# Weight chunks in four buffers, with loads and VectorE's maxima moved a chunk ahead

## The diff under test

Chunks 2, 3 and 6 get other homes: chunk 2 the space of the raw query weights, chunks 3 and 6 the rows `xn` of the first layer norm. The loads of chunks 2 and 3 wait for the last use of that space, and the later ones for chunks that GpSimd finishes earlier than before; their places in SyncE's order move accordingly. Constants get four slots in place of two. VectorE now takes chunks 2 and 3 in tile 0, 4 and 5 in tile 1, 6 in tile 2 and 7 in tile 3; GpSimd keeps its order. In tiles 0 and 1 VectorE's second `lower_q` moves behind the second chunk. Since chunk 6 lies in the rows that `normalize2(0)` writes, ScalarE waits there for GpSimd to finish the first half of chunk 6.

```diff
+        chunk_home = [hid[:, 0, :], hid[:, 1, :], flat(wq_raw), flat(xn[:]), hid[:, 0, :], hid[:, 1, :],
+                      flat(xn[:]), hid[:, 0, :]]
-        WQ_AT = {0: (2,), 1: (3, 4), 2: (5,), 3: (6,), 4: (7,)}
+        WQ_AT = {0: (2, 3), 1: (4, 5), 2: (6,), 3: (7,)}
+        POOL_WQ_AT = {0: (2,), 1: (3, 4), 2: (5,), 3: (6,), 4: (7,)}
             def load_chunk(c, hf):
-                at_least(sp, wchunk_q, 2 * (c - 2) + hf + 1)
+                if c == 2:
+                    sp.wait_ge(wq_lo_ready, 2)
+                elif c == 3:
+                    sp.wait_ge(t1_done, TILES)
+                elif c > 3:
+                    sp.wait_ge(wchunk_q, 2 * {4: 0, 5: 1, 6: 3, 7: 4}[c] + hf + 1)
...
             place_values()
+            load_chunk(2, 0)
+            load_chunk(2, 1)
             place_b()
-            for c in range(WCHUNKS):
+            for hf in range(2):
+                load_chunk(4, hf)
+                transpose_chunk(0, hf)
+            load_chunk(3, 0)
+            load_chunk(3, 1)
+            load_bias(2)
+            for hf in range(2):
+                load_chunk(5, hf)
+                transpose_chunk(1, hf)
+            load_bias(3)
+            for hf in range(2):
+                transpose_chunk(2, hf)
+            load_bias(4)
+            for hf in range(2):
+                load_chunk(6, hf)
+                transpose_chunk(3, hf)
+            load_bias(5)
+            for hf in range(2):
+                load_chunk(7, hf)
+                transpose_chunk(4, hf)
+            load_bias(6)
+            for c in range(5, WCHUNKS):
                 for hf in range(2):
-                    if c + 2 < WCHUNKS:
-                        load_chunk(c + 2, hf)
                     transpose_chunk(c, hf)
...
             def normalize2(t):
                 act.wait_ge(ln2_scales, t // 2 + 1)
+                if t == 0:
+                    act.wait_ge(wchunk_q, 2 * 6 + 1)
...
             def scale_weights(c):
-                at_least(dve, wchunk_q, 2 * (c - 1))
+                at_least(dve, wchunk_q, 2 * (c - HS + 1))
...
                 for c in more_chunks:
                     weight_maxima(c, 0)
-                for g in Q_AT.get(t, ()):
+                late_q = Q_AT.get(t, ())
+                for g in late_q[:1]:
                     lower_q(1, g, Q_BANKS[g % 2])
                 for c in more_chunks:
                     weight_maxima(c, 1)
                     scale_weights(c)
+                for g in late_q[1:]:
+                    lower_q(1, g, Q_BANKS[g % 2])
```

More of the change, by code:

```diff
@@ L61, in xattn_ffn @@
     NB, XB = F // BLOCK, D // BLOCK
+    HS = 4
     B_FC, B_PROJ, B_OUT, BS = 0, F // D, F // D + 1, F // D + 2
@@ L137, in xattn_ffn @@
         ham = sb("ham", [P, NB], F32)
-        hmag = sb("hmag", [P, 2, NB], F32)
+        hmag = sb("hmag", [P, HS, NB], F32)
         raw_fc = wfc_t[:].rearrange("p f a b -> p (f a b)").bitcast(F32).rearrange("p (r d) -> p r d", r=2 * DC)
@@ L149, in xattn_ffn, with flat @@
         b_terms = b_stage[:, 2:4, :].rearrange("p k n -> p (k n)").bitcast(BF16)[:, 0:3 * P].rearrange("p (k n) -> p k n", n=P)
+        def flat(ap):
+            return ap.rearrange("p a b -> p (a b)")
+        chunk_home = [hid[:, 0, :], hid[:, 1, :], flat(wq_raw), flat(xn[:]), hid[:, 0, :], hid[:, 1, :],
+                      flat(xn[:]), hid[:, 0, :]]
         q_lo = [q_lo_first[:], wq_lo[:].rearrange("p t (g n) -> p g t n", n=P)]
@@ L202, in xattn_ffn @@
         x2_ready = sem("x2_ready")
-        wchunk_loaded = [[sem(f"wchunk_loaded{i}_{hf}") for hf in range(2)] for i in range(2)]
+        wchunk_loaded = [[sem(f"wchunk_loaded{c}_{hf}") for hf in range(2)] for c in range(WCHUNKS)]
         wchunk_amax, wchunk_exp, wchunk_mag = sem("wchunk_amax"), sem("wchunk_exp"), sem("wchunk_mag")
@@ L280, in load_chunk @@
                     src = w_fc[first:first + F // D // 2 * P, :].rearrange("(r p) d -> p r d", p=P)
-                    dst = hid[:, c % 2, half].rearrange("p (r d) -> p r d", r=WCH // 2)
+                    dst = chunk_home[c][:, half].rearrange("p (r d) -> p r d", r=WCH // 2)
                 else:
                     r = c - WCHUNKS // 2
-                    src, dst = w_proj[r * P:(r + 1) * P, half], hid[:, c % 2, half]
-                sp.dma_start(dst, src).then_inc(wchunk_loaded[c % 2][hf], 16)
+                    src, dst = w_proj[r * P:(r + 1) * P, half], chunk_home[c][:, half]
+                sp.dma_start(dst, src).then_inc(wchunk_loaded[c][hf], 16)
             def transpose_chunk(c, hf):
@@ L384, in quantize_weights @@
                     half = slice(hf * (F // 2), (hf + 1) * (F // 2))
-                    w = by_block(hid[:, c % 2, half], NB // 2)
-                    magic = spread(hmag[:, c % 2, hf * (NB // 2):(hf + 1) * (NB // 2)], NB // 2, BLOCK)
+                    w = by_block(chunk_home[c][:, half], NB // 2)
+                    magic = spread(hmag[:, c % HS, hf * (NB // 2):(hf + 1) * (NB // 2)], NB // 2, BLOCK)
                     nc.gpsimd.tensor_tensor(w, w, magic, ALU.add).then_inc(wchunk_sum, 1)
@@ L448, in _ @@
                     quantize_x(i)
-                for c in WQ_AT.get(t, ()):
+                for c in POOL_WQ_AT.get(t, ()):
                     quantize_weights(c)
@@ L705, in weight_maxima @@
                 half = slice(hf * (F // 2), (hf + 1) * (F // 2))
-                dve.wait_ge(wchunk_loaded[c % 2][hf], 16 * (c // 2 + 1))
+                dve.wait_ge(wchunk_loaded[c][hf], 16)
                 at_least(dve, wchunk_mag, c)
                 nc.vector.tensor_reduce(w_maxima(c)[:, hf * (NB // 2):(hf + 1) * (NB // 2)],
-                                        by_block(hid[:, c % 2, half], NB // 2),
+                                        by_block(chunk_home[c][:, half], NB // 2),
                                         AX_X, ALU.max, apply_absolute_value=True).then_inc(wchunk_amax, 1)
@@ L717, in scale_weights @@
                 dve.wait_ge(wchunk_exp, c + 1)
-                at_least(dve, wchunk_q, 2 * (c - 1))
-                nc.vector.tensor_scalar(hmag[:, c % 2, :], w_maxima(c), TINY, MAGIC,
+                at_least(dve, wchunk_q, 2 * (c - HS + 1))
+                nc.vector.tensor_scalar(hmag[:, c % HS, :], w_maxima(c), TINY, MAGIC,
                                         ALU.max, ALU.mult).then_inc(wchunk_mag, 1)
```

## The program it belongs to

```
x = x + cross_attention(layernorm(x), ctx)        # 16 heads of 32, 77 keys, bias of 16 x 2048 x 77 per batch
def lowprec_linear(x, w, b):                      # x and w rounded in blocks of 32 along K
    # per block: e = floor(log2(max|v|)); v = round(v / 2**(e-3)) * 2**(e-3)
    return einsum('bsk,nk->bsn', block_quant(x), block_quant(w)) + b
x = x + lowprec_linear(gelu(lowprec_linear(layernorm(x), w_fc, b_fc)), w_proj, b_proj)
# x: 4 x 2048 x 512, w_fc: 2048 x 512, w_proj: 512 x 2048
```

## Baseline

| | |
|---|---|
| median of 3 runs | 206.15 us (205.49 to 216.28) |
| profiled execution, its time | 203.88 us |
| its span on the slowest core | 201.7 us |
| PE busy | 180.9 us (90%) |
| DVE (VectorE) busy | 151.3 us (75%) |
| POOL (GpSimd) busy | 132.4 us (66%) |
| ACT (ScalarE) busy | 96.8 us (48%) |
| POOL idle ahead of the first pass on a chunk (L387), released by VectorE's `hmag` | 11.0 us |
| chain that ended last: DMA `hid<-w_proj` | 3% of the span |

### Profiler output for the unedited kernel

One profiled execution on the slowest core, in us unless ns is written; L12 is line 12 of the kernel. 1 busy time (PEld: TensorE's weight loads), 2 busy tenths in 40 slices (PEclk: granted clock), 3 DMA queues, 4 the chain that ended last, 5 costly groups with the idle time before them and its releaser, 6 DMA issues.

```text
span 201.7 us, 4084 instructions; the slowest of 8 cores (198.0 to 201.7 us)
## 1 busy us (share of the span) xinstructions
PE 180.9 (90%) x1100; PEld 127.7 (63%) x1100; DVE 151.3 (75%) x270; ACT 96.8 (48%) x245; POOL 132.4 (66%) x129
## 2 busy tenths in 40 slices
PE   5959999888979995998799899989976999999993
PEld 5959848766878794987588877754423444444451
DVE  1679896599497695897996945885898988877831
ACT  2025411858663383658566879235615255143140
POOL 6450617798995997899889346444496967846440
PEclk9997999999999999999999999999999999999999
DMA  6899999249999799979903600022225153362521
GB/s 144 265 268 334 307 310 291 77 113 220 276 354 211 222 193 196 291 189 251 225 6 63 44 0 5 0 53 56 49 57 104 27 129 69 92 156 52 156 96 60
DMA packets 42544, 30.30 MB, mean 150 GB/s; under 512 B 33778, under 2 KB 34844, under 8 KB 42524
## 3 DMA queue, kind: packets, MB, share of 16 engines
q1 hardware_dynamic: 42255, 30.00, 59.9%
q10 hardware_dynamic: 269, 0.06, 0.1%
HBM read 19.91 MB, written 2.12 MB: 109 GB/s over the span
## 4 chain that ended last, share of the span: by engine, by line
PE 51%; issue 14%; DVE 12%; POOL 7%; ACT 6%; DMA 5%; ACTq 2%; DVEq 1%; SPq 0%; POOLq 0%
PE psum L1035 12%; PE psum L1010 11%; PE psum L965 4%; POOL hid L387 4%; DMA hid<-w_proj 3%; ACT prob L494 3%; PE psum L954 2%; PE psum L1056 2%; POOL hq L390 2%; PE psum L922 2%; PE psum L929 2%; PE psum L925 2%; DMA x_all<-x 2%; ACTq L559 2%; PE psum L1064 2%
## 5 line engine op out<-in xcount | busy, mean ns | idle before, releaser
L387 POOL TENSOR_TENSOR hid<-hid,hmag 128x1024 f32<-128x1024 f32 x16 | 30.6, 1915 | 11.0 <-DVE hmag L719 11.0
L461 POOL TENSOR_TENSOR hq<-hid,hmag 128x512 bf16<-128x512 f32 x24 | 24.8, 1048 | 18.7 <-DVE hid L779 18.7
L494 ACT ACTIVATE prob<-prob,nmx 128x77 f32<-128x77 f32 x128 | 34.0, 350 | 4.4 <-issue 4.0
L390 POOL TENSOR_TENSOR hq<-hid,hmag 128x1024 bf16<-128x1024 f32 x16 | 30.7, 1916 | 2.3
L524 ACT ACTIVATE psum<-psum 128x512 f32<-128x512 f32 x32 | 18.6, 584 | 27.8 <-PE psum L1010 27.7
L1010 PE MATMUL psum<-wfc_t,xn 128*128 128x512 bf16 x128 | 30.3, 380 | 0.0
L1035 PE MATMUL psum<-wpj_t,prob 128*128 128x512 bf16 x128 | 29.1, 379 | 0.0
L1035 PEld LDWEIGHTS psum<-wpj_t,prob 128*128 128x128 bf16 x128 | 12.5, 98 | 14.8
L965 PE MATMUL psum<-pairs 124*128 124x66 f32 (+1 forms) x160 | 20.7, 271 | 1.2 <-ACT pairs L502 1.1
L965 PEld LDWEIGHTS psum<-pairs 124*128 124x128 f32 x160 | 19.4, 191 | 2.2 <-issue 2.0
L1010 PEld LDWEIGHTS psum<-wfc_t,xn 128*128 128x128 bf16 x128 | 11.5, 98 | 13.6 <-issue 2.3
(11 more groups left out here) (115 smaller groups left out, 353.7 us busy)
## 6 DMA issues: line engine op xcount, KB each, us to landing
bias_in<-bias SPq DMA_DIRECT2D x8, 616.0 KB, 5.9
hid<-w_fc SPq DMA_DIRECT2D x8, 512.0 KB, 10.0
hid<-w_proj SPq DMA_DIRECT2D x8, 512.0 KB, 5.1
x_all<-x SPq DMA_DIRECT2D x8, 256.0 KB, 7.4
out<-x_all SPq DMA_DIRECT2D x8, 256.0 KB, 2.3
wfc_t<-wk SPq DMA_DIRECT2D x1, 1024.0 KB, 8.9
wpj_t<-wq SPq DMA_DIRECT2D x2, 512.0 KB, 10.9
wfc_t<-wv SPq DMA_DIRECT2D x1, 1024.0 KB, 12.7
```

The costliest lines, as they stand in the source:

```text
L387: nc.gpsimd.tensor_tensor(w, w, magic, ALU.add).then_inc(wchunk_sum, 1)
L390: nc.gpsimd.tensor_tensor(by_block(hq[:, c % 2, half], NB // 2), w, magic, ALU.subtract).then_inc(wchunk_q, 1)
L461: nc.gpsimd.tensor_tensor(by_block(hq[:, t % 2, part], XB), by_block(hid_slot[t % 3][:, part], XB), spread(hmag[:, t % 2, k * XB:(k + 1) * ...
L494: last = nc.scalar.activation(part, part, ACT.Exp, bias=nmx[:, t % 2, h:h + 1])
```

## A guess before measuring

TensorE, nearly always busy between 50 and 120 us, was taken as the bound, with gains only where it waits for VectorE. 206.15 - 1.3 = 204.9 us, 202.6 to 207.0 in 8 of 10 cases.

## On the chip

Change in run time: +2.9%.

| | before | changed |
|---|---|---|
| median of 6 runs each | 205.06 us | 211.49 us |
| lowest | 204.22 us | 209.29 us |
| ratio | 1 | 1.0292, 95% interval 1.0239 to 1.0345 |
| profiled execution, its time | 203.88 us | 211.04 us |
| its span on the slowest core | 201.7 us | 209.2 us |

A forecast was written before the change was run, and what follows sets the result against it.

The forecast's parts named there:

- The load of chunk 3 still leaves SyncE's queue near 47 us: Tile 0: chunk 3's load leaves as early as before, now behind chunk 4; VectorE reads it at about 51.5 us.
- A stall of 2 us, which the slack in tiles 1 to 3 takes up: Tile 0: VectorE stalls 2 us for chunk 3, and slack in later tiles absorbs it.
- the sum: Whole kernel: 206.15 us less 1.3 us gained in tile 4 gives 204.9 us.
- this very way to a slower kernel: Chunk 3 lands later still, second `lower_q` holds up scores and bias by 3 us or more, unrecovered by later tiles: 208 us.
- The gains forecast: TensorE's waits for VectorE in tiles 2 (2.08 us) and 4 (1.34 us) go: 3.4 us at most, 1.3 us kept.
- What tile 2 gains, tile 3 gives back: ScalarE's wait for chunk 6 before the second norm lasts until 90.6 us, cancelling tile 2's gain; 1.3 us of tile 4 remains.
- the 86.6 us of the forecast: GpSimd starts chunk 6 near 86.6 us instead of 90.39, after chunks 2 to 5 and 1.3 us of layer-norm scalars.
- about 70: Tile 2: chunk 6 is loaded from about 66 and 70 us on, so VectorE's wait there should go.

The follow-up runs named there:

- chunk 3 loaded first: The changed kernel with both halves of chunk 3 loaded ahead of chunk 4 and of chunk 0's transposes; ratio 1.0115, 206.6 us.

## Review

### Why the prediction was wrong: a stall taken for 2 us with slack behind it

**The measured cause.** The changed kernel is 2.9% slower because VectorE asks for weight chunk 3 in tile 0, a tile earlier than before, while the load of chunk 3 leaves later than before. VectorE stands still for 4.2 to 7.7 us, TensorE waits for the `lower_q` behind it, the step that makes the low part of the queries for its scores, and is then granted a lower clock. The time from tile 0's last product to tile 1's grows from 15.8 us to 23.2 us at the median of the eight cores, 28.8 us on the worst. With both late loads, chunk 3 and the bias of tile 2, sent ahead of chunk 4, the interval is 15.8 to 18.0 us and the kernel takes 1.011 of the time before; with the bias alone ahead it is 21.0 to 25.6 us.

**"The load of chunk 3 still leaves SyncE's queue near 47 us" failed.** It left at 49.3 us or later, on one core at 53.1. The forecast had seen that chunk 4 now goes ahead of chunk 3; that alone takes no longer than the loads of chunk 2 that stood there before (4.5 us from 44.74 to 49.28 us on the slowest core, 5.1 us from 41.95 to 47.09 us before). What it missed is that chunk 2's loads now stand ahead of the small store of the bias rows, for which SyncE waits. From the end of the value rows' issue, the last thing ahead in the queue, to the first bias rows passed 6.0 to 8.3 us on the eight cores, where it was 2.6 to 4.7 us before: 1.1 to 1.9 us to issue chunk 2's loads, and 4.5 to 7.0 us in place of 2.5 to 4.6 us from the store to the rows. No run moved chunk 2's loads behind the store, so that they make it slow is read from the order of the queue and not shown by itself. The Trainium skill, page "DMA: Bandwidth & Descriptors", section "Queues, rings and completion order", says that each DMA engine takes up a queue's descriptors in order; no run here tests that by itself. What the runs show is that the time of issue decides: chunk 3 issued at 45.28 us cost VectorE no wait, at 53.23 us 9.46 us.

**"A stall of 2 us, which the slack in tiles 1 to 3 takes up" is the step that decided.** It put the stall at nothing in the sum. The size was off by two to four times, and there was no slack to take it up: TensorE, busy for nearly all of tiles 1 to 3, cannot catch up. The time from tile 1 to tile 5 is 36.8 us on every core of the changed kernel, however long the interval before it was (18.5 to 28.8 us). The forecast had named this very way to a slower kernel, a later chunk 3 with the second `lower_q` held up behind it, but at 208 us, and with a chance of only 0.05 for anything over 2% slower; it came out at 211.49 us.

**The clock was in no term of the sum.** After the standstill TensorE's granted clock was 0.50, which is 1.2 GHz, from 60 to 70 us on the slowest core, and a matmul of the scores (128x308) took 0.46 us in place of 0.30. With 72 transposes that nobody reads put into the standstill VectorE's wait stayed, the clock was 1.00 from 55 to 75 us on all cores, and the ratio to the kernel before was 1.0165 (1.0071 to 1.0259) in place of 1.0292. The Trainium skill, page "TensorE: Matmul & The Clock Gate", section "Part 1: The HAM clock gate", names 1.2 and 2.4 GHz as the two states of the array, the lower one that of an idle array; the trace agrees. So the loss between tiles 0 and 1 is about 5.2 us of standstill (21.05 - 15.8 us with the clock kept up) and 2.1 us of lower clock (23.2 - 21.05) at the median.

**The gains forecast came, in the changed kernel, and larger than forecast.** TensorE's waits ahead of `transpose_o` in tiles 2 and 4 did go. From tile 1 to tile 5 the changed kernel takes 36.8 us in place of 39.15 us at the median, 2.35 us less, where 1.3 us had been forecast. But part of this hangs on the stall, as the last paragraph of this section tells.

**"What tile 2 gains, tile 3 gives back" was wrong in size.** The forecast let ScalarE's new wait for chunk 6, ahead of the second norm, eat all that tile 2 gains. The wait exists, but it grew only from 2.1 to 2.7 us, and TensorE's wait behind it from 0.7 to 1.3 us. The waits in the changed kernel, slowest core, 25 to 130 us (who waited for whom: us in total, times, longest):

```profile
ACT xn L549 <- POOL hq L424: 2.7, 1, 2.7
PE psum L993 <- DVE o_lo L729: 1.3, 1, 1.3
```

The same two waits before the change, slowest core, by releasers of its own:

```profile
ACT xn L513 <- POOL nmr L413: 2.1, 1, 2.1
PE psum L954 <- DVE o_lo L693: 0.7, 1, 0.7
```

With chunk 3 and the bias sent ahead of chunk 4, three cores had neither a late chunk 3 nor a late chunk 6. There GpSimd took up chunk 6 at 85.3 to 85.8 us, close to the 86.6 us of the forecast, and TensorE's wait was 1.5 us; tiles 1 to 5 took 37.0 us, so the new wait did not eat the gain. The forecast had GpSimd right and the price for TensorE wrong.

**What stays open.** With chunk 3 and the bias sent ahead of chunk 4 the kernel was still 1.1% (0.1 to 2.1%) behind the kernel before. The trace puts that to chunk 6: its second half left at 68.4 to 72.5 us, where the forecast had about 70, came 2.4 to 2.6 us late on four cores, and the clock dips after it (0.71 from 80 to 85 us on one of them). Tiles 1 to 5 then took 39.35 us at the median, no less than the 39.15 us before the change. So part of tile 2's gain in the changed kernel came only because the stall in tile 0 gave chunk 6 time to land. No run has tested this part by itself, nor why on some cores the clock is low in tile 0 already.

### What to carry to other kernels

A consumer that is moved ahead in its engine's order needs its load moved ahead in the queue as well: write down, for every load, when it leaves, behind what, and when it is first asked for. In a kernel whose engines work in order, a wait early in a chain of tiles is paid in full, unless a later wait can be shown to end at a fixed time that does not move with it. When one late load is cured, look for the next one that it hid, and look at a standstill of TensorE twice: at its length, and at the granted clock behind it.

### What was not expected of the hardware

- On the slowest core a standstill of about 6 us on TensorE was followed by half clock until 73.7 us, 15 us after the first product behind it; with 72 transposes that nobody reads in its place (4.18 us) the clock was full from 55 to 75 us on every core.
- The rows that need an 18 KB store went out 4.5 to 7.0 us after it over the eight cores when it was issued right after 1 MB of loads, and 2.5 to 4.6 us after it in the kernel before, without them ahead.
- The issue of a DMA transpose holds SyncE's queue for very different times: 1.22 us at the least (kernel before), 4.65 us with the loads of chunks 3 and 4 under way (chunk 3 loaded first), 5.83 us on the slowest core of the changed kernel. The loads behind it in the queue leave that much later.
